# Two transformer layers on eight cores: where in the plan weights are loaded, and by which engine epsilon is added

**Profile.** The page is one execution under the profiler, slowest core; times in us unless marked ns, Lnnn a source line. Parts: engine busy times, 40 slices in busy tenths (PEclk is TensorE's granted clock), DMA queues, the critical chain, the costliest instruction groups (busy, mean ns, idle before and its releaser), DMA issues.

```text
span 809.6 us, 13953 instructions; the slowest of 8 cores (801.7 to 809.6 us)
## 1 busy us (share of the span) xinstructions
PE 719.6 (89%) x4956; PEld 476.9 (59%) x4956; DVE 479.8 (59%) x1031; ACT 381.9 (47%) x751; POOL 136.3 (17%) x196
## 2 busy tenths in 40 slices
PE   3785999879999999979899996997998799999678
PEld 3563566547556566547576565775566465655376
DVE  4283878277878888874664233225834788883321
ACT  2134546412667776655745742121662046668320
POOL 6311112010212222232102202010111000000110
PEclk9998899989999999998899996999999689999889
DMA  5869163481666665557573137655543212221061
GB/s 139 238 194 262 48 159 73 114 203 34 190 174 187 184 183 148 170 142 219 153 219 92 40 115 225 218 162 153 145 114 72 79 32 67 66 54 58 32 198 63
DMA packets 85385, 109.66 MB, mean 135 GB/s; under 512 B 11757, under 2 KB 73870, under 8 KB 84934
## 3 DMA queue, kind: packets, MB, share of 16 engines
q1 hardware_dynamic: 83098, 108.27, 47.9%
q0 software_dynamic: 1920, 0.26, 0.2%
q10 hardware_dynamic: 300, 0.25, 0.1%
HBM read 69.12 MB, written 35.81 MB: 130 GB/s over the span
## 4 chain that ended last, share of the span: by engine, by line
PE 69%; DVE 12%; DMA 10%; SPq 3%; issue 3%; ACT 2%; POOL 1%; DVEq 0%; POOLq 0%; ACTq 0%
PE pr L1343 18%; PE po L1362 16%; PE pd L1329 9%; DVE mxC L1177 4%; DMA room<-parts 4%; DMA QS<-scr_q 4%; PE pd L1250 3%; PE pd L1298 3%; PE pd L1309 3%; PE pf L1329 3%; DVE mxS L1177 2%; PE pf L1269 2%; PE pf L1277 2%; PE pd L1289 2%; PE pd L1277 1%
## 5 line engine op out<-in xcount | busy, mean ns | idle before, releaser
L1057 ACT ACTIVATE ET<-pr 128x512 f32<-128x512 f32 (+1 forms) x510 | 277.0, 596 | 161.0 <-PE pr L1343 155.4
L1177 DVE TENSOR_REDUCE mxC<-pd 128x1 f32<-128x400 f32 (+1 forms) x368 | 192.3, 565 | 53.4 <-PE pd L1329 52.7
L1343 PEld LDWEIGHTS pr<-QS,KS 128*128 128x128 f32 (+1 forms) x1020 | 137.8, 188 | 105.5 <-ACT ET L1057 66.7
L1343 PE MATMUL pr<-QS,KS 128*128 128x256 f32 (+1 forms) x1020 | 191.2, 310 | 1.0 <-ACT ET L1057 0.9
L1329 PE MATMUL pd<-KS,QS 128*128 128x400 f32 (+2 forms) x466 | 151.1, 400 | 37.7 <-DMA QS<-scr_q 16.2
L1362 PE MATMUL po<-ET,V 128*32 128x256 f32 (+1 forms) x2040 | 164.0, 394 | 0.1
L1329 PEld LDWEIGHTS pd<-KS,QS 128*128 128x128 f32 x466 | 87.3, 202 | 56.9 <-issue 23.5
L1177 DVE TENSOR_REDUCE mxS<-pd 128x1 f32<-128x512 f32 x98 | 62.8, 678 | 30.8 <-PE pd L1329 30.5
L942 POOL DMA_DIRECT2D QS<-MT x60 | 33.5, 560 | 266.1 <-DVE MT L1195 266.1
L1362 PEld LDWEIGHTS po<-ET,V 128*32 128x32 f32 (+1 forms) x2040 | 39.9, 107 | 64.0 <-ACT ET L1057 29.5
L1177 DVE TENSOR_REDUCE mxC<-pf 128x1 f32<-128x400 f32 (+1 forms) x112 | 63.2, 565 | 13.2 <-PE pf L1329 13.2
(11 more groups left out here) (119 smaller groups left out, 730.6 us busy)
## 6 DMA issues: line engine op xcount, KB each, us to landing
room<-parts SPq DMA_DIRECT2D x60, 320.0 KB, 4.2
KS<-scr_k SPq DMA_DIRECT2D x90, 150.0 KB, 3.3
parts<-room SPq DMA_DIRECT2D x40, 256.0 KB, 2.4
raw<-ff_w_dram SPq DMA_DIRECT2D x40, 192.0 KB, 3.3
QS<-scr_q SPq DMA_DIRECT2D x60, 100.0 KB
scr_k<-split SPq DMA_DIRECT2D x12, 400.0 KB
scr_q<-split SPq DMA_DIRECT2D x36, 128.0 KB
KS<-scr_k SPq DMA_DIRECT2D x30, 150.8 KB, 3.2
```

The costliest lines, as they stand in the source:

```text
L1057: activation(ET[0:q.rows[k], s % 2, e, :], pr[job % PR][0:q.rows[k], :], ACT.Exp).then_inc(score_free, 1)
L1177: v.reduce_max(mx[q.kind][:, t, h, c:c + 1], banks[UNIT_BANK[no]][:, 0:last - first], AX_X).then_inc(unit_free, 1)
L1343: ins = mm(pr[job % PR][0:m, p * TQ:(p + 1) * TQ], keys, queries, start=True, stop=True)
```

**Old kernel.**

| what | value |
|---|---|
| median of 3 runs | 814.81 us (813.6 to 852.9) |
| profiled execution, its time | 811.38 us |
| its span, slowest core | 809.6 us (cores 801.7 to 809.6) |
| PE busy | 719.6 us, 89% |
| DVE busy | 479.8 us, 59% |
| ACT busy | 381.9 us, 47% |
| POOL busy | 136.3 us, 17% |
| HBM read, written | 69.12 MB, 35.81 MB |

**Task.**

```python
h1 = _ln(x, n1_g, n1_b)
x = _attn(h1, h1, q1, k1, v1, o1_w, o1_b, heads) + x
h2 = _ln(x, n2_g, n2_b)
x = _attn(h2, context, q2, k2, v2, o2_w, o2_b, heads) + x
h3 = _ln(x, n3_g, n3_b)
proj = h3 @ ff_w1 + ff_b1
a, g = jnp.split(proj, 2, axis=-1)
ff = a * jax.nn.gelu(g, approximate=False) @ ff_w2 + ff_b2
return ff + x

def _ln(x, g, b):
    m = jnp.mean(x, axis=-1, keepdims=True)
    v = jnp.mean(jnp.square(x - m), axis=-1, keepdims=True)
    return (x - m) * jax.lax.rsqrt(v + EPS) * g + b
```

**Modification.** A table, LOADS, gives a step of the attention for each bulk load of the sync engine. Before, the biases of norms 2 and 3, o1, q2, o2 and the first two ff_w1 rows were all issued in the slot of step 4; ff_w2 of layer 0 behind the last transpose of the context; and each layer 1 weight as soon as its last layer 0 user was through. The kv2 reload stays there. The first chunks of the feed-forward ring are issued behind the first output projection (o2) in passes 1 and 2, where they were issued behind t3, the transposition that follows norm 3; pass 0 keeps t3. VectorE adds epsilon to the variance in place of GpSimd. GpSimd waits for both normalised tiles before its first bias addition, where it waited for each.

```diff
@@ -485,6 +485,13 @@
 WEIGHTS = {"qkv1": [("q1", 1), ("k1", 1), ("v1", 1)], "o1": [("o1", 1)], "o2": [("o2", 1)], "q2": [("q2", 1)],
            "kv2": [("k2", 0), ("v2a", 0), ("v2b", 0)], "ff_w2": [("ff2", 1)]}
 RELOAD = {k: max(filled(s, i) for s, i in users) for k, users in WEIGHTS.items()}
+
+
+_S0, _C0, _C1, _C2 = (GROUP_OF[kind, i, 0].step0 for kind, i in (("S", 0), ("C", 0), ("C", 1), ("C", 2)))
+LOADS = {_S0 + 4: ("bias", 1, 0), _S0 + 5: ("weights", "o1", 0), _S0 + 10: ("weights", "q2", 0), _S0 + 17: ("weights", "o2", 0),
+         _S0 + 18: ("bias", 2, 0), _S0 + 22: ("raw", 0, 0), _S0 + 24: ("raw", 1, 0),
+         _C0 + 3: ("weights", "ff_w2", 0), _C0 + 15: ("weights", "qkv1", 1), _C0 + 28: ("weights", "q2", 1), _C0 + 40: ("weights", "o1", 1),
+         _C2 + 5: ("weights", "ff_w2", 1), _C2 + 20: ("weights", "o2", 1)}
 
 
 def repeated(a, rows, row, times):
@@ -788,6 +795,19 @@
                     sp.dma_start(OA[q.kind][to + DH * h:to + DH * h + DH, q.g // 2, :], from_[32 * h:32 * h + DH, :]
                                  ).then_inc(rows_moved[q.n % SUM_RING], 16)
 
+            def load_now(what, k, l):
+                if what == "bias":
+                    load_bias(k, l)
+                if what == "raw":
+                    load_raw(k)
+                if what == "weights":
+                    if l:
+                        sp.wait_ge(fill_ready, RELOAD[k])
+                    elif k == "ff_w2":
+
+                        sp.wait_ge(fill_ready, filled("tc", 0))
+                    load_weights(k, l)
+
             def behind(place):
                 s, i, f = place[:3]
                 if s in SPLIT_STAGES:
@@ -797,21 +817,14 @@
                     store_parts(n)
                     if n + 2 < len(W_SPLIT):
                         load_raw(n + 2)
-                if s == "tc" and FILL[place[:3]] == filled("tc", 0) - 1:
-
-                    sp.wait_ge(fill_ready, filled("tc", 0))
-                    load_weights("ff_w2", 0)
-                if s in STAGE:
-                    no = FILL[place[:3]]
-                    for k, count in RELOAD.items():
-                        if count == no + 1:
-                            sp.wait_ge(fill_ready, count)
-                            load_weights(k, 1)
+                if s in STAGE and FILL[place[:3]] + 1 == RELOAD["kv2"]:
+                    sp.wait_ge(fill_ready, RELOAD["kv2"])
+                    load_weights("kv2", 1)
                 if s in LN_STAGES and i == 1 and f == HT - 1:
 
                     sp.wait_ge(bias_done, HT * (LN0[s, i] + 1))
                     load_bias(int(s[1]) - 1, 1)
-                if s == "t3" and f == 0:
+                if (s, f) == (("o2", 0) if i else ("t3", 0)):
                     for cc in range(2 * FM * i, 2 * FM * i + chunk_ring(i)):
                         load_chunk(cc)
                 if s in ("g", "a"):
@@ -856,13 +869,8 @@
             last = []
             for z, slot in enumerate(PLAN):
 
-                if slot.step == LATER:
-                    for n in range(1, 3):
-                        load_bias(n, 0)
-                    for k in ("o1", "q2", "o2"):
-                        load_weights(k, 0)
-                    for n in range(2):
-                        load_raw(n)
+                if slot.step in LOADS:
+                    load_now(*LOADS[slot.step])
                 for q, part in slot.staged:
                     stage_group(q, part)
                 if 0 <= z - FIRST_STAGED < len(TC_CHUNKS):
@@ -899,8 +907,6 @@
             def root_and_bias(stage, i, t):
                 no, l = LN0[stage, i], layer(stage, i)
                 at = HT * no + t
-                pool.wait_ge(mean_done, at + 1)
-                gp.tensor_scalar(rstd[:, 0, t:t + 1], mv[:, t, 1:2], EPS, None, ALU.add).then_inc(var_done, 1)
                 pool.wait_ge(var_done, at + 1)
                 gp.tensor_tensor(rstd[:, 1, t:t + 1], rstd[:, 0, t:t + 1], minus_half[:, :], ALU.pow).then_inc(rstd_done, 1)
                 if t == HT - 1 and (stage, i) == ("n1", 1):
@@ -914,7 +920,8 @@
                 pool.wait_ge(bias_in[int(stage[1]) - 1], 16 * (l + 1))
                 for each in range(HT):
                     tile = HT * half(i) + each
-                    pool.wait_ge(norm_done, HT * no + each + 1)
+                    if not each:
+                        pool.wait_ge(norm_done, HT * (no + 1))
                     gp.tensor_tensor(X[:, tile, :], X[:, tile, :], brow[:, int(stage[1]) - 1, :], ALU.add).then_inc(bias_done, 1)
 
             def beside(place):
@@ -1103,6 +1110,8 @@
                 v.bn_stats(stats[:, t, :], X[:, tile, :]).then_inc(stats_done, 1)
                 dve.wait_ge(stats_done, HT * no + t + 1)
                 v.bn_aggr(mv[:, t, :], stats[:, t, :]).then_inc(mean_done, 1)
+                dve.wait_ge(mean_done, HT * no + t + 1)
+                v.tensor_scalar(rstd[:, 0, t:t + 1], mv[:, t, 1:2], EPS, None, ALU.add).then_inc(var_done, 1)
                 if t < HT - 1:
                     return
 
```

**Estimate beforehand.** TensorE, busy for 89% of the span, was taken as the bound, so only its idle stretches could be won. Gains of 7 + 1.5 + 6 + 0.5 = 15 us, less 1.5, took 814.8 to about 801 us, range 791 to 811.

**After the run.** Run time went down by 1.7%.

The changed kernel takes 799.57 us (median of 6 runs, 797.64 to 802.03) against 814.2 us for the kernel before in the same comparison: ratio 0.983, 95% interval 0.9809 to 0.985. The time forecast was 801 us.

What follows compares the result with a forecast made beforehand.

Steps and rivals of the forecast that it cites:

- Main cause: Slice 3 of the page: bulk loads ahead of a query load leave TensorE idle; moving them wins 7 us.
- The norms: Epsilon on VectorE takes one hand-over out of each norm; few norms are on the chain: 0.5 us.
- the later bias additions: In the norms: starting the bias additions later was said not to touch the chain, so no gain was counted.
- The early chunks: Feed-forward passes 1 and 2 find up to five weight chunks loaded, cutting TensorE's waits: 6 us.
- The last self attention: At its start, ff_w2 and the o2 reload no longer sit near the 3.08 us of issue: 1.5 us.
- What is given back: Cross attention: the loads moved there share the queue with key and query staging, costing 1.5 us.
- the way to the other side: Moved loads, ff_w2 above all, each precede a query load; two 9 us delays eat the gain, ending near 820 us.

**Why the prediction was right, and where it was wrong.**

The time fell where it was forecast, 799.6 us against 801. The sum behind it had one right main term, one missed and several mis-sized ones, and their errors largely cancelled: that it ended 1.4 us from the measured time is in good part luck.

**Main cause, forecast and shown.** The reload of qkv1, the loads of o1, q2 and o2 and the first ff_w1 rows, over 3.3 MB, were issued within 7 us in the sync queue in front of a query load, which took 13.68 us to land while TensorE stood still. With the loads put at fixed steps and nothing else changed, the stretch between the maxima of the fourth and fifth attention group fell from 18.6 to 8.4 us on the median core, as with the full change. These 10.2 us are most of the 13.4 us by which the median core's span fell.

**Its size was too small.** The prediction counted 7 us and took it from the excess of the query load's time; measured were 10.2. The term left out is the clock: on core 0 TensorE waited 8.0 us and then worked some 6 us at half of its full clock (granted 0.50 from 78 to 84 us; in the 4.8 us of these in which it was busy it did 18 matmuls, where the changed kernel does 51 in 6 us). By estimate the low clock cost about 3 us there and 2.4 us on the median core. The prediction also overlooked ff_w2, 1.64 MB, issued behind the query load; moving that load alone won only 1.3 us there. To count the bytes in front, and not all bytes, was the better choice. The Trainium skill, page "DMA: Bandwidth & Descriptors", section "Queues, rings and completion order", says that each DMA engine takes the descriptors of one ring in order. By that rule a load behind the urgent one should matter little, and 1.3 of 10.2 us agree in the main.

**The norms were a failed step.** The prediction gave the norms 0.5 us, for a hand-over of epsilon in a few of them, and said that the later bias additions are not on the path. They were. Started tile by tile on GpSimd, they ran beside VectorE's second normalised tile and stretched it from 0.45 to 0.97 us in eight norms, and TensorE's transpose waits for that tile. With the two norm parts undone together the kernel took 0.9889 of the time before, against 0.983 with them: about 5 us. By the timelines the eight norms are 6.3 us shorter, of which the hand-over makes about 2.6 by estimate and the bias additions the rest; no run separates them. The trace before held the hint: the chain that ended last has the normalisation in it five times at 0.97 to 0.98 us, where the median of its instructions is 0.446. The Trainium skill, page "SBUF — State Buffer", section "Who interferes with whom", says that a VectorE instruction in a mode with both port pairs, which `tensor_scalar` can enter, contends with GpSimd for the shared pair, that whoever issues first holds it for the whole instruction, and that the other fully blocks. The trace agrees on who gives way: GpSimd's addition began 0.06 us earlier, and VectorE's instruction ended 0.18 us behind the addition's end (767.52 against 767.34 us). It does not bear out that all of it waited, as 0.18 us is less than the 0.45 us that the instruction takes alone; in which mode it ran no run here shows.

**The early chunks were oversized.** Forecast 6 us; alone they measured 0.9998 of the time before, with an interval from 2.4 us faster to 2.1 us slower. The step that failed is taking all the waits for chunks of the two later feed-forward passes as gone. What went was the wait at the head of a pass alone. In pass 1 that was 2.4 to 3.5 us on the 8 cores, and it went on all of them; but the ring has five rooms for chunks, later chunks were waited for longer, and all waits of pass 1 fell only from 5.0 to 3.3 us on the median core. In pass 2 the profile had shown no wait for the first chunk on any core, and the waits stayed as they were.

**The last self attention** was forecast 1.5 us for the ff_w2 and o2 reloads taken away; with the load table alone the stretch fell by 2.8 us, from 23.2 to 20.4, and with the full change by 2.1. The 3.08 us of issue that the prediction pointed at are 2.04 us in the changed kernel's chain. No run moves these two loads alone.

**What is given back was too small.** Forecast 1.5 us; the cross attention from 216 to 433 us is 4.5 us longer (2.0, 0.1 and 2.4 in its three stretches). For the first part a cause is shown: ff_w2 now stands at the fourth cross step, half a microsecond in front of key loads. Moved there alone in the kernel before, it made TensorE wait 1.7 to 3.8 us, was followed by a low clock, and the kernel took 1.0033 of the time. This is the way to the other side that the prediction named (moved loads in front of a query load, two delays of 9 us), at about a quarter of its size. Moved on by 49 steps in the changed kernel, it took the pause with it on all 8 cores, won 1 us of that stretch and lost 1.5 in the next. The reload of qkv1, 1.47 MB further on, wasn't the cause of that first part: put 37 steps later it left it at 51.8 us. The 2.4 us from 335 to 433 us lie where the feed-forward pass 0 begins, which the prediction took as unchanged: TensorE's wait for its chunks rose from 1.5 to 2.7 us on the median core, and the granted clock over the stretch fell from 0.95 to 0.93. What causes this stays open; single cores vary from 94 to 99 us there in both kernels.

**The sum.** Forecast 7 + 1.5 + 6 + 0.5 less 1.5; measured about 10.2 + 2.1 to 2.8 + 0 to 1.7 + 5 less 4.5. The three parts measured one by one (0.69%, 0.02% and about 0.6%) come to 1.3%, the whole to 1.7%; the intervals of 0.2 to 0.4% each cover the difference, so whether the parts also help each other stays open.

**What to carry to other kernels.**

Bulk loads that nothing needs soon cost most just in front of a small load that the busiest engine waits for, and the clock lost behind the pause is part of the price; look at the granted clock behind every gap, and check what each load's new place puts it in front of. When an instruction stands in the chain of waits at twice its usual length, look at what GpSimd does in the same half microsecond. Filling a ring earlier moves a wait; it removes it only as far as the transfers keep up afterwards.

**What the runs showed of the hardware.**

A pause of 3.54 us was followed by a low granted clock as one of 8.0 us was: with ff_w2 alone moved, the clock was 0.64 from 220 to 226 us on core 5, a window that begins 1.2 us behind the pause, and in the kernel before 0.50 from 78 to 84 us on core 0, in which the pause ended. Not every pause was: in the changed kernel four cores paused for 1.5 to 2.2 us at the start of the stretch from the 12th to the 14th group's maxima, and their granted clock was 1.00 over the whole stretch. And the spread among the cores differs between the kernels: before, the slowest core lay 3.7 us over the mean in the runs (4.3 on the other chip), with the load table alone 6.3, with the early chunks alone 5.1, with the full change 5.0. As the slowest core is the metric, the mean fell by more than the time did in the experiment with the load table (8.6 against 6.0 us). Why the spread differs stays open.
